# One run of 80 row tiles per sparse layer in place of two runs of 44, with split weight arrays and stepwise expert addresses

## The diff under test

Both halves of a sparse layer share one table and one run of 80 tiles: half 0's full tiles, then for every expert one tile that holds the rest of half 0's rows and the first of half 1's, then half 1's other tiles. VectorE's placing of rows gets more steps for that, and half 1's rows go out ten to a tile from the first tile on, with ten more ahead of them. The first table load that may need half 1's rows is that of tile 29. TensorE's start waits for the routing of both halves. The ring of result buffers grows from 12 to 20. The wide weights lie in one array for each of six chunks; the next tile's expert and its two base addresses are worked out in three steps between the up products. `combine` of the last layer's half 0 is woven from tile 60 on.

```diff
-YRING = 12
-ROWS_BY = 34
-TILES = -(-((TOPK * NTOK + E * (ROWS - 1)) // ROWS) // UNROLL) * UNROLL
+YRING = 20
+ROWS_PER = 10
+JOIN_AT, JOIN_OVER = 60, 66
+TILES = -(-(HALVES * TOPK * NTOK // ROWS + E) // UNROLL) * UNROLL
+FULL = -(-(TOPK * NTOK - E * (ROWS - 1)) // ROWS)
+SHARED = TOPK * NTOK // ROWS + E
+SEG = 3 * E
...
-        u = np.pad(w[f"L{l}_ffn_{n}"], ((0, 0), (0, pad), (0, 0))).transpose(2, 0, 1).reshape(C, E * HP)
+        u = np.pad(w[f"L{l}_ffn_{n}"], ((0, 0), (0, pad), (0, 0))).reshape(E, NCH, CH, C).transpose(3, 1, 0, 2).reshape(C, E * HP)
...
-        gA, gB = sb("gA", [P, E * NCH * CH], FP16), sb("gB", [P, E * NCH * CH], FP16)
-        uA, uB = sb("uA", [P, E * NCH * CH], FP16), sb("uB", [P, E * NCH * CH], FP16)
-        dW = sb("dW", [CH, E * NSP * 2 * C], FP16)
-        dV = dW[:, :].rearrange("p (k s c) -> p k s c", s=2, c=C)
+        gA, gB, uA, uB = ([sb(f"{n}{j}_", [P, E * CH], FP16) for j in range(NCH)] for n in ("gA", "gB", "uA", "uB"))
+        dW = [sb(f"dW{j}_", [CH, E * 2 * C], FP16) for j in range(NSP)]
+        dV = [t[:, :].rearrange("p (k s c) -> p k s c", s=2, c=C) for t in dW]
...
-        late = wD[1][:, :].bitcast(FP32)
+        late = w01[:, 0:2 * (YRING - UNROLL) * SUB * C].bitcast(FP32)
...
-            if (l, h) == (NL - 1, 1):
-                todo, begin, over = [LN1 + k / 4 for k in range(8)], 5 * G, 8 * G
-            else:
-                todo, begin, over = stages(SPARSE), G, INNER * G
+        def inner():
+
+            todo, begin, over = [LN1 + k / 4 for k in range(8)], JOIN_AT * G, JOIN_OVER * G
...
+                mixed = (FULL - UNROLL - ahead) // UNROLL
...
+                rows_sent(l, 0)
...
+                        if i is mixed and i * UNROLL + k + UNROLL + ahead == FULL:
+                            rows_sent(l, 1)
...
-                with sp.Fori(1, LOOPS - 2) as i:
+                with sp.Fori(1, mixed) as i:
+                    body(i)
+                body(mixed)
+                with sp.Fori(mixed + 1, JOIN_AT // UNROLL - 2) as i:
+                    body(i)
+                bring(l, 0)
+                with sp.Fori(JOIN_AT // UNROLL - 2, LOOPS - 2) as i:
                     body(i)
                 body(LOOPS - 2, last=True)
...
-            def back(l, h, aside, early):
-
-                for _ in range(early):
-                    next(aside, None)
-                todo = TOPK * NT - early
...
+            def back(l):
+
+                rows = scatter(l, 1)
                 for t in range(TILES):
-                    for _ in range(min(todo, (t + 1) * todo // ROWS_BY) - min(todo, t * todo // ROWS_BY)):
-                        next(aside, None)
-                    pool.wait_ge(s["y_done"], tile_base(l, h) + t + 1)
-                    r = ring(tile_base(l, h) + t)[0]
+                    for _ in range(ROWS_PER if t > 0 else EARLY + ROWS_PER):
+                        next(rows, None)
+                    pool.wait_ge(s["y_done"], tile_base(l) + t + 1)
+                    r = ring(tile_base(l) + t)[0]
                     for u in range(SUB):
-                        pool.indirect_dma_start(y_d[h], bass.IndirectOffsetOnAxis(ids[h][:, t * SUB + u:t * SUB + u + 1], 0),
-                                                ysb[r][:, u * C:(u + 1) * C], None, bounds_check=TOPK * NTOK - 1,
+                        pool.indirect_dma_start(y_d, bass.IndirectOffsetOnAxis(ids[:, t * SUB + u:t * SUB + u + 1], 0),
+                                                ysb[r][:, u * C:(u + 1) * C], None, bounds_check=HALVES * TOPK * NTOK - 1,
                                                 oob_is_err=False).then_inc(y_st[r], 16)
...
+                left, home, room = (part[:, k, :] for k in range(3))
+                count, tiles, ends, off = (r8[:, k, :] for k in range(4))
+                begin, jump = r8[:, 4, :], r8[:, 5, :]
+                if h == 0:
+                    link(v.tensor_scalar(off, count, float(1 - ROWS), None, ALU.add))
+                else:
+                    link(v.tensor_tensor(off, count, room, ALU.subtract))
+                link(v.tensor_tensor(cv, bc(off, MAXE), bt(kc("thr"), E), ALU.is_gt))
+                link(v.tensor_reduce(tiles, cv, AX.X, ALU.add))
+                link(v.tensor_tensor_scan(ends, one.broadcast_to([P, E]), tiles, 0.0, ALU.mult, ALU.add))
+                link(v.tensor_tensor_scan(off, one.broadcast_to([P, E]), count, 0.0, ALU.mult, ALU.add))
+                link(v.tensor_tensor(off, count, off, ALU.subtract))
+                link(v.tensor_tensor(incl[:, :, :], incl[:, :, :], bc(off, NT), ALU.add))
+                if h == 0:
+                    last = ends[:, E - 1:E]
+                    link(v.tensor_copy(seg[:, 0:E], ends))
+                    link(v.tensor_scalar(seg[:, E:2 * E], kc("up8"), last, None, ALU.add))
+                    link(v.scalar_tensor_tensor(left, tiles, float(-ROWS), count, ALU.mult, ALU.add))
+                    link(v.tensor_scalar(room, left, -1.0, float(ROWS), ALU.mult, ALU.add))
+                    link(v.tensor_scalar(home, seg[:, E:2 * E], float(ROWS), float(-ROWS), ALU.mult, ALU.add))
+                    link(v.tensor_scalar(off, tiles, float(ROWS), None, ALU.mult))
+                    link(v.scalar_tensor_tensor(jump, ends, float(-ROWS), home, ALU.mult, ALU.add))
+                    link(v.scalar_tensor_tensor(begin, ends, float(ROWS), off, ALU.mult, ALU.subtract))
+                    link(v.tensor_tensor(home, home, left, ALU.add))
+                    bound = off
+                else:
+                    link(v.tensor_scalar(seg[:, 2 * E:], ends, seg[:, 2 * E - 1:2 * E], None, ALU.add))
+                    link(v.tensor_tensor(jump, ends, tiles, ALU.subtract))
+                    link(v.tensor_tensor(jump, jump, kc("up8"), ALU.subtract))
+                    link(v.tensor_scalar(jump, jump, float(E), float(ROWS), ALU.add, ALU.mult))
+                    begin, bound = home, room
+                over = ex[:, 0:E * NT].rearrange("p (e t) -> p e t", e=E)
+                link(v.tensor_tensor(over, incl[:, :, :], bc(bound, NT), ALU.is_ge))
+                link(v.tensor_tensor(over, over, bc(jump, NT), ALU.mult))
+                link(v.tensor_tensor(incl[:, :, :], incl[:, :, :], bc(begin, NT), ALU.add))
+                link(v.tensor_tensor(incl[:, :, :], incl[:, :, :], over, ALU.add))
...
+                if h == 0:
+                    ev = eidf.rearrange("p (t e) -> p t e", e=2 * E)
+                    link(v.tensor_tensor(ev, bt(seg[0:1, 0:2 * E], NEID), bc(kc("tile", 1), 2 * E), ALU.is_le))
+                    link(v.tensor_reduce(eidr, ev, AX.X, ALU.add))
+                    link(v.scalar_tensor_tensor(eidr, ev[:, :, E - 1], float(-E), eidr, ALU.mult, ALU.add))
+                    v.scalar_tensor_tensor(eidr, ev[:, :, 2 * E - 1], float(-E), eidr, ALU.mult, ALU.add).then_inc(s["route_ready"], 1)
+                    v.wait_ge(s["route_ready"], n_of(l, h) + 1)
+                    return
...
+                words, chosen, bases = {}, {}, {}
+
+                def fetch(i):
+
+                    words[i] = pe.value_load(eid[0:1, ds(i, 1)])
+
+                def settle(t, step):
+
+                    i, k = divmod(t, UNROLL)
+                    if step == 0:
+                        chosen[t] = pe.snap((words[i] >> (3 * (k + 1))) & (E - 1), min_val=0, max_val=E - 1)
+                    else:
+                        n = (CH, 2 * C)[step - 1]
+                        bases[t, step - 1] = pe.snap(pe.to_reg(chosen[t] * n), min_val=0, max_val=(E - 1) * n)
+
+                def up23(i, k, g, ahead):
                     q = k * g_ + g
                     if g == 0:
                         pe.wait_ge(s["xT_done"], i * UNROLL + (tb + k + 1))
+                    at = ds(bases[i * UNROLL + k, 0], CH)
                     for w, bank, freed, filled in (((gA, gB), q % 2, "s_ready", "g_ps"), ((uA, uB), 2 + q % 2, "prod_ready", "h_ps")):
                         wait_from(pe, s[freed], i * (UNROLL * g_) + (gb + q - 1))
                         for c in range(2):
                             o = slice(c * ROWS, (c + 1) * ROWS)
-                            at = ds(e * (NCH * CH) + (2 * g + c) * CH, CH)
-                            pe.matmul(PB[bank][0:CH, o], w[0][:, at], xT[k][:, :], start=True, stop=False)
-                            ins = pe.matmul(PB[bank][0:CH, o], w[1][:, at], xT[k][:, :], start=False, stop=True)
+                            pe.matmul(PB[bank][0:CH, o], w[0][2 * g + c][:, at], xT[k][:, :], start=True, stop=False)
+                            ins = pe.matmul(PB[bank][0:CH, o], w[1][2 * g + c][:, at], xT[k][:, :], start=False, stop=True)
+                            if ahead and filled == "h_ps" and c == 0:
...
+                                settle(i * UNROLL + k + 1, g)
...
+                    at = ds(bases[i * UNROLL + k, 1], 2 * C)
                     for c in range(2):
```

(58 more changed lines are left out.)

175 lines of the change are left out of this document (78 added, 97 removed).

## The computation

```python
def _L2_ffn_ref(x, router_w, w1, w2, w3):        # layer 3 is the same
    B, T, C = x.shape                             # C = 64, hidden width 682
    flat = x.reshape(-1, C)
    probs = jax.nn.softmax(flat @ router_w.T, axis=-1)
    topk_probs, topk_idx = jax.lax.top_k(probs, 2)
    topk_probs = topk_probs / (jnp.sum(topk_probs, axis=-1, keepdims=True) + 1e-09)
    onehot = jax.nn.one_hot(topk_idx, 8, dtype=flat.dtype)
    gates = jnp.einsum('nk,nke->ne', topk_probs, onehot)
    h1 = jnp.einsum('nc,ehc->neh', flat, w1)
    h3 = jnp.einsum('nc,ehc->neh', flat, w3)
    h = jax.nn.silu(h1) * h3
    y = jnp.einsum('neh,ech->nec', h, w2)
    return jnp.einsum('ne,nec->nc', gates, y).reshape(B, T, C)

x = x + _L2_conv_ref(_ln_c(x), ...)
t = _to_tokens(x)
t = t + _L2_ffn_ref(_ln_t(t), ...)
x = _from_tokens(t, x)
x = x + _L3_conv_ref(_ln_c(x), ...)
t = _to_tokens(x)
t = t + _L3_ffn_ref(_ln_t(t), ...)
```

## Where the time went without the edit

| | |
|---|---|
| time, median of 3 (lowest to highest) | 2186.96 us (2184.5 to 2187.88) |
| profiled execution: time, span | 2194.57 us, 2192.7 us |
| busy TensorE (PE) | 1575.5 us, 72% |
| busy VectorE (DVE) | 1723.9 us, 79% |
| busy ScalarE (ACT) | 1357.5 us, 62% |
| busy GpSimd (POOL) | 967.6 us, 44% |
| sparse tiles run | 176 (4 runs of 44) |
| first and last product of `gA` | 1092.1 and 2163.1 us |

### Its profile

The page is one execution under the profiler, slowest core; times in us unless marked ns, Lnnn a source line. Parts: engine busy times, 40 slices in busy tenths (PEclk is TensorE's granted clock), DMA queues, the critical chain, the costliest instruction groups (busy, mean ns, idle before and its releaser), DMA issues.

```text
span 2192.7 us, 50079 instructions
## 1 busy us (share of the span) xinstructions
PE 1575.5 (72%) x16820; PEld 1176.3 (54%) x16820; DVE 1723.9 (79%) x2989; ACT 1357.5 (62%) x2471; POOL 967.6 (44%) x920
## 2 busy tenths in 40 slices
PE   4467678677777676786399988993323499987994
PEld 3334345344444344344388877883222388876884
DVE  3657776886876758787789987999778789988996
ACT  0246665676787767695278876885220178876884
POOL 1014343442221312274077774555228677773553
PEclk8568776787898758697599999997555599998997
DMA  7000000000000300000011112111100111112112
GB/s 319 0 26 2 1 27 1 1 1 1 1 1 1 129 1 1 5 27 21 3 41 41 39 30 74 30 30 53 71 2 22 28 40 40 42 30 67 31 32 93
DMA packets 53097, 77.24 MB, mean 35 GB/s; under 512 B 14905, under 2 KB 37642, under 8 KB 50206
## 3 DMA queue, kind: packets, MB, share of 16 engines
q1 hardware_dynamic: 30658, 43.26, 6.3%
q0 software_dynamic: 22208, 30.81, 4.2%
HBM read 40.89 MB, written 35.19 MB: 35 GB/s over the span
## 4 chain that ended last, share of the span: by engine, by line
PE 34%; DVE 18%; issue 4%; ACT 2%; POOL 1%; DMA 1%; SPq 0%; POOLq 0%; DVEq 0%; ACTq 0%
PE bank L1668 11%; PE bank L1669 10%; PE bank L1682 5%; PE bank L1684 3%; DVE tmp L1110 2%; DVE x L1349 2%; PE bank L1564 1%; POOL y L635 1%; PE bank L1422 1%; PE bank L1654 1%; DVE tmp L1087 1%; DVE xn L936 1%; DVE st L934 1%; DVE xn L955 1%; DVE hl L1338 1%
## 5 line engine op out<-in xcount | busy, mean ns | idle before, releaser
L651 POOL TENSOR_TENSOR x<-x,ysb 128x256 f32<-128x256 f32 x248 | 236.5, 953 | 667.6 <-DVE ysb L1355 660.1
L801 ACT ACTIVATE hb<-bank,bias_sb 128x512 f32<-128x512 f32 x432 | 300.7, 696 | 217.6 <-issue 110.6
L598 POOL DMA_INDIRECT rows<-rowsb,pos x288 | 306.5, 1064 | 203.2 <-DVE pos L1212 116.7
L635 POOL DMA_INDIRECT y<-w1d,ids x232 | 254.1, 1095 | 166.3 <-DVE w1d L1262 110.8
L1272 DVE TENSOR_TENSOR act<-bank,act 114x512 f32<-114x512 f32 x352 | 241.7, 687 | 93.1 <-ACT act L819 51.0
L819 ACT ACTIVATE act<-bank 114x512 f32<-114x512 f32 x352 | 210.3, 598 | 161.6 <-PE bank L1669 152.5
L1668 PE MATMUL bank<-xT,gA 128*114 128x256 f16 x1056 | 288.3, 297 | 15.6 <-issue 2.6
L1669 PE MATMUL bank<-xT,gB 128*114 128x256 f16 x1056 | 273.6, 279 | 0.0
L1668 PE MATMUL bank<-xT,uA 128*114 128x256 f16 x1056 | 267.0, 278 | 8.9 <-DVE act L1272 8.8
L1669 PE MATMUL bank<-xT,uB 128*114 128x256 f16 x1056 | 269.7, 279 | 0.0
L1682 PE MATMUL bank<-dW,hl 114*128 x2112 | 257.2, 222 | 5.2 <-DVE hl L1276 5.1
(11 more groups left out here) (252 smaller groups left out, 3594.1 us busy)
## 6 DMA issues: line engine op xcount, KB each, us to landing
xs<-rows SPq DMA_DIRECT2D x176, 65.0 KB
stage<-up SPq DMA_DIRECT2D x8, 1368.0 KB, 7.9
rows<-land POOLq DMA_DIRECT2D x8, 1137.5 KB, 17.6
rows<-rowsb,pos POOLq DMA_INDIRECT x288
y<-w1d,ids POOLq DMA_INDIRECT x232, 2.4
stage<-down SPq DMA_DIRECT2D x2, 1368.0 KB
rowsb<-y SPq DMA_DIRECT2D x4, 640.0 KB, 6.0
rows<-land POOLq DMA_DIRECT2D x4, 585.0 KB, 20.4
```

The source lines that it names most:

```text
L598: pool.indirect_dma_start(rows_d[l - SPARSE][h], bass.IndirectOffsetOnAxis(pos[h][:, k, j:j + 1], 0), words(h)[:, j * RW // 2:(j + 1) * RW ...
L635: pool.indirect_dma_start(y_d[h], bass.IndirectOffsetOnAxis(ids[h][:, t * SUB + u:t * SUB + u + 1], 0), ysb[r][:, u * C:(u + 1) * C], None ...
L651: pool.tensor_tensor(xv, xv, tg[u % 2], ALU.add).then_inc(s["added"], 1)
L801: ins = a.activation(dst[:, 0:SPAN * P], PB[w % 3][:, :], ACT.Gelu, scale=1.0 / WSCALE, bias=b1T[l][:, at:at + 1])
```

## Measured

Change in run time: -4.5%.

The changed kernel takes 2088.29 us (median of 4, 2087.81 to 2089.14) against 2187.42 us (2184.5 to 2190.04) for the kernel before: a ratio of 0.9548 (95% interval 0.9531 to 0.9564), 99 us less. The profiled execution took 2089.14 us, its span is 2087.3 us. The predicted 2076 us missed by 12 us, inside the range.

What follows compares the result with a forecast made beforehand. TensorE, VectorE and ScalarE were taken as nearly full in sparse tiles, with the rate of 4.40 us a tile setting the end. Sum: 2187 - 70 - 33 + 14 - 22 = 2076 us, range 2045 to 2104.

Steps and rivals of the forecast that it cites:

- Fewer tiles: Sparse layers: eight tiles fewer in each, at 4.40 us a tile, 16 x 4.40 = 70 us saved.
- The breaks between the halves: Layers 2 and 3, between half 0 and half 1: windows short of matmuls, 15 and 17 us; 33 us saved for both.
- The faster tile: TensorE inside a tile and at its turn: simpler addresses give back idle time, 0.14 us a tile, 22 us over 160 tiles.
- VectorE as the cap: Sparse tiles: VectorE, busy 4.0 us a tile, limits how much faster a tile can get.
- The later start and the longer placing: Start of each sparse layer: TensorE waits for half 1's routing, placing has more steps; 6 us each, 2 more in layer 3, together 14.
- GpSimd and the rows in time: Half 1's rows: 72 rows and 12 results take 108 us, before tile 29's load at 119 us; larger ring covers held results.
- Slower by register work between the up products: TensorE stalls on every product group, 1.5 us a tile, 240 us, about 2338 us; slower by over 0.2% had chance 0.03.

## Review

### Why the prediction was about right, and for a part of it by the wrong cause

The main cause of the 99 us is the single run of tiles. The changed kernel with its weights left in one array, which has the single run but not the faster tile, took 2110.2 us, 77 us less than the 2187.4 us of before. On top of the single run the split weight arrays bring the other 22 us, down to 2088.3 us.

- **Fewer tiles, forecast at 16 x 4.40 = 70 us.** This held. The kernel with the weights in one array still needs 4.41 us a tile, and 160 tiles in place of 176 are 70 us.
- **The breaks between the halves, forecast at 33 us.** The size was right, and the forecast did not say why they cost that. It counted the matmuls that the windows around a break lacked. In the kernel before, SyncE's queue held the fetch of half 0's results ahead of half 1's seventh tile, and that fetch waited for GpSimd's backlog. Moving the fetch took the kernel before to 2164.3 us, 24 us less. The other stall of each break, for half 1's own rows, costs 4.3 us in layer 2 and 4.7 us in layer 3: 33 us in all.
- **The faster tile, forecast at 22 us.** The size was right (the mean tile went from 4.40 to 4.28 us, 160 x 0.12 = 19 us), but the prediction laid it to simpler addresses and did not name the arrays. With the old expert reads and address arithmetic put back and only the arrays split, the kernel took 2087.2 us, as fast as the changed one. With the steps kept and the arrays put back it took 2110.2 us. One array for all chunks costs TensorE's sequencer 12 register operations of 46 ns a tile at its products; split arrays leave 2, and the sum of register work falls by 140 ns a tile. The steps themselves moved time about: with the old reads one tile in four took 4.73 us and the others 4.1, with the steps one took 4.53 us and the others 4.2. The turn of a tile did fall from 0.30 to 0.13 us, but the settling put a wait of 0.26 us inside the middle product group. That the wrong cause gave the right number is luck.
- **VectorE as the cap.** True as a floor, but farther off than the changed kernel's 48 us busy in 50 suggests. With one fixed expert, which leaves out the choice of weights, the kernel took 2036.4 us, with tiles of 3.96 us, close to the 3.93 us of VectorE's own operations. Between 3.96 and 4.28 us a tile lies register work.
- **The later start and the longer placing, forecast at 14 us.** This is the term that was mis-sized most. It measured 22 us: 8.9 us from the one-hot step to the first product in each layer, and 4.1 us more for layer 3's half 0. Of each 8.9 us, 5.4 are TensorE's start waiting for half 1's routing and 3.5 the placing. With the first four tiles' experts handed over earlier, the 5.4 us went and the kernel took 2080.4 us.
- **Not forecast, to the good: 8 us.** In the last layer the kernel before ran all eight steps of half 0's combine among its tiles, which cost 7.1 us; the changed kernel runs three of them there, for 1.7 us. That is 5 us. The convolution stage ahead of layer 3 took 119.6 to 121.3 us in every kernel with split arrays and 123.1 to 123.6 us in every one without, the single run with one array among them. So the arrays bring 3 us there; the reason was not tried.
- **Not forecast, to the bad: 2 us at the end.** VectorE runs 5 of 8 pieces of half 0's combine behind the last tile, while GpSimd sends the last results. Its last four indirect DMAs took 1.97, 1.22, 1.10 and 1.22 us, against 0.98 each in the kernel before and in the kernel that had that combine woven in earlier. The first of them is decided by which of the two engines begins. In the five kernels where VectorE's first piece began 0.06 to 0.10 us before it, it took 1.97 to 2.01 us; in the four where that piece began 0.16 to 0.20 us after it, it took 0.98 us, and the end was 1.3 to 2.0 us shorter, with the pieces in the same place. The Trainium skill, page "SBUF — State Buffer", section "SBUF: two separate sides", says that a GpSimd operation that reads SBUF and a VectorE operation with two SBUF inputs hold a shared port pair in turn. The direction of these rows agrees; no run took the port apart from the rest.
- **GpSimd and the rows in time.** The forecast of 1.28 us an indirect DMA, and of a ring that just covers it, held. There was no wait for rows or buffers, and with 12 buffers in place of 20 the kernel took 2128.1 us.
- **Slower by register work between the up products.** The forecast's other side named a real cost and a far too large price: 1.5 us a tile was feared, and leaving out all register work gave back 0.3.

Added up, the terms as measured are 70 + 33 + 19 + 8 - 22 - 2 = 106 us. The two traces differ by 105 us, with 3 us against the change in the dense layers, which it leaves alone, so that 2 us are not accounted for. The forecast's terms make 111 us, the medians differ by 99. So of the 12 us by which the forecast was too low, 5 lie in its terms: the start was 8 us dearer, the tile gave 3 less and the end took 2, and 8 us that it did not see made up for most of that. The rest is mostly that the profiled execution of before took 7 us more than its median; in which stage is not known.

### What to carry to other kernels

When a queue serves two purposes in order, read what stands ahead of the stalled transfer, not only what the stalled engine waits for: one fetch put 16 loads further back was worth 24 us. When weights are addressed by a register, look at the sequencer's instructions per tile: splitting an array so that no constant is added gave 22 us, and a pitch of a power of two, which lets one base serve all, 25 us more. Where work is done once in several tiles, compare the tiles by their place: a mean of 4.28 us hid one of 4.53 us among three of 4.2. To price a stall, add up the results on both sides of it: a gap of 13.2 us where 4.4 is usual cost 4.3 us and not 8.8. A change that speeds up the steady part needs the slowest feeder checked against it: with two runs of tiles the same split arrays gave nothing (2186.2 us), because GpSimd's pace set when the halves met.

### What was not expected of the hardware

- TensorE looked 95% busy in the kernel before, and yet register work on its sequencer set the tile's pace: 140 ns less of it a tile, by split arrays, made a tile 0.12 us faster, and 138 ns less, by the single base, another 0.12 us. The sum alone does not tell the time, though: the steps have 55 ns more than the old reads, with split arrays, and were as fast (2088.3 and 2087.2 us).
- An indirect DMA of GpSimd took 1.97 us where a VectorE operation had begun 0.10 us before it, and 0.98 us where the same operation began 0.20 us after it.
- TensorE's busy time stays at 49.3 to 49.6 us in 50 while the tiles go from 4.27 to 4.17 us, with the granted clock at 1.00 in both. It could not show that 0.3 us of each tile was left to gain.
